# Six more pairs of zero products on TensorE in the first context group's maxima, and one output copy earlier on ScalarE

## The edit

The list of `warm` operations becomes a stream of its own, `z`, with 20 entries instead of 14. The first 14 keep their places. The other six go to sequence 0's first context group: three ahead of the shift rows `t`, and one each behind three of the following `m` tiles. The output copy `y` of self-attention's second sequence, group 1, stood behind two more key tiles (`k`) and moves ahead of them, since each new `warm` waits until the sums in the bank have been copied out.

```diff
-        u=[("warm", "z", 0, n) for n in range(WARM)] + [("sums", *tile) for tile in tiles],
+        u=[("sums", *tile) for tile in tiles],
+        z=[("warm", "z", 0, n) for n in range(WARM)],
...
-WARM = 14
+WARM = 20
...
-auuuuuuuaavmdduuubvimmummkuuuttdkrsmsmxxuummssyxtmxkrstqkuduxmyxssdrsxmmuumyuuxyrm00t0m000sxm0mvsvti0mx0stxs0d
-vmxymmuumkmuumkxmsmksmtmxkysmmsmxuxeuqmmmyuumtyxmmss11uxmsuxmsumxxs1smmsupx0msmuxxxxumsxumms1smuumtsmmsuxdmxus
+azzzzzzzaavmddzzzbvimmzmmkzzzttdkrsmsmxxuummssyxtmxkrstqkuduxmyxssdrsxmmuumyuuxyrm00t0m000sxm0mvsvti0mx0stxs0d
+vmxymmuumkmuumkxmsmyksmzzztmxksmzmsmzsmzxuxeuqmmmyuumtyxmmss11uxmsuxmsumxxs1smmsupx0msmuxxxxumsxumms1smuumtsmmsu
...
                 if name == "warm":
                     if ("queries4", "s", 0, 0) in PLAN[:PLAN.index(op)]:
                         pe.wait_ge(o_zeroed, 1)
+                    at_least(pe, o_copied, earlier(op, "o_copy"))
                     for _ in range(2):
                         mm(ps[:, O_BANK, S:2 * S], zeros[:, 0:P], zeros[:, 0:S], start=True, stop=True)
```

More of the change, by code:

```diff
@@ L155, in streams @@
         o=[(name, "e", b, 0) for b in range(B) for name in ("sum_t", "stat3", "rstd3", "apply3", "out")])
-WARM = 14
+WARM = 20
 ORDER = """
-auuuuuuuaavmdduuubvimmummkuuuttdkrsmsmxxuummssyxtmxkrstqkuduxmyxssdrsxmmuumyuuxyrm00t0m000sxm0mvsvti0mx0stxs0d
-vmxymmuumkmuumkxmsmksmtmxkysmmsmxuxeuqmmmyuumtyxmmss11uxmsuxmsumxxs1smmsupx0msmuxxxxumsxumms1smuumtsmmsuxdmxus
[L163 to L167, removed]
+azzzzzzzaavmddzzzbvimmzmmkzzzttdkrsmsmxxuummssyxtmxkrstqkuduxmyxssdrsxmmuumyuuxyrm00t0m000sxm0mvsvti0mx0stxs0d
+vmxymmuumkmuumkxmsmyksmzzztmxksmzmzsmzxuxeuqmmmyuumtyxmmss11uxmsuxmsumxxs1smmsupx0msmuxxxxumsxumms1smuumtsmmsu
+xdmxusmsxum11xuyvmssumusmuuxx1xxmssu1mmssmmusxxxm1vvumxtxxxxumssmuumsxumsumsu1smsmuumsumsumssyxxmmeeeuumxxsume
+eseexxuxx1msmuxtmxxxxssmyuumsumsumssmuxumxsuxxmssxxmmuuxxmsumsusmutmssxmuuxxwxywxxmsxdxuxxxxxsmuusmsumsuwmsuxm
+sumssmmuumssmuumuumss2tmswwwmxusmusmu2sxxxsmuusmwwyusxxmusmsxxxumx2xxmussmxuxuwmsusmutxxumysxxxwsmwwuumss2umsu
+smusu2msuxxu2smsumsumsuxxwxxmxxss222txxuu2uxss2uss222uuwwsyusususuxsuxsxx22usuxsu2222xxsxuuux33wxxyh3332h33hhh
+hh33333hhhhhhhhh333hhh3hh33hh33hhhhh3hhhhhhhhhohhhoohhhhhhhhhhhhhhhhooooooo
 """
```

## The program it belongs to

```python
# D=128, H=16 heads of 8, S=256 query rows, 1601 context rows, E=8, FF=512
def _attn(q_in, k_in, v_in, wq, bq, wk, bk, wv, bv, wo, bo, causal):
    Q = (q_in @ wq + bq).reshape(Bq, Sq, H, HD)
    Kp = (k_in @ wk + bk).reshape(Bq, Sk, H, HD)
    V = (v_in @ wv + bv).reshape(Bq, Sk, H, HD)
    scores = jnp.einsum('bqhd,bkhd->bhqk', Q, Kp) / jnp.sqrt(jnp.float32(HD))
    if causal:
        scores = jnp.where(mask, scores, -jnp.inf)
    a = jax.nn.softmax(scores, axis=-1)
    o = jnp.einsum('bhqk,bkhd->bqhd', a, V).reshape(Bq, Sq, Dm)
    return o @ wo + bo

x = _layernorm(x + _attn(x, x, x, ..., True), ln1_g, ln1_b)
x = _layernorm(x + _attn(x, ctx, ctx, ..., False), ln2_g, ln2_b)
x = _layernorm(x + _moe(x, ...), ln3_g, ln3_b)
```

## Where the time went without the edit

| | us |
|---|---|
| time, median of 3 runs (301.19 to 301.53) | 301.2 |
| the profiled execution's own time | 300.83 |
| its span, first to last instruction of the slowest core (core 3) | 299.3 |
| spans of the eight cores | 295.6 to 299.3 |
| busy PE / DVE / ACT / POOL on core 3 | 266.1 / 226.2 / 205.1 / 117.3 |

### Its profile

How to read it: one execution, slowest core, us unless ns; L and a number is a source line. 1 busy time by engine, 2 the same in 40 slices (tenths; PEclk the granted TensorE clock), 3 DMA queues, 4 the chain that set the end, 5 groups by cost and what they waited for, 6 DMA issues and landing times.

```text
span 299.3 us, 8640 instructions; the slowest of 8 cores (295.6 to 299.3 us)
## 1 busy us (share of the span) xinstructions
PE 266.1 (89%) x2717; PEld 147.2 (49%) x2717; DVE 226.2 (76%) x471; ACT 205.1 (69%) x311; POOL 117.3 (39%) x192
## 2 busy tenths in 40 slices
PE   7779888888998999999899999999888889989980
PEld 4544446523243443433343334334323779979970
DVE  2776547587768899889899999888556676888873
ACT  3435864647146778788788968999998747967750
POOL 8035631339570103101001488485694273320322
PEclk9999999998559999999999999999999979999997
DMA  6912137005517940000000033222110000000001
GB/s 171 318 35 72 40 68 152 9 0 121 129 34 159 193 102 2 3 2 1 3 2 2 10 99 106 75 70 72 38 35 5 1 3 0 0 2 2 2 0 35
DMA packets 11626, 16.28 MB, mean 54 GB/s; under 512 B 2864, under 2 KB 6832, under 8 KB 11584
## 3 DMA queue, kind: packets, MB, share of 16 engines
q1 hardware_dynamic: 11440, 15.58, 20.5%
q10 hardware_dynamic: 144, 0.16, 0.2%
HBM read 13.01 MB, written 2.72 MB: 53 GB/s over the span
## 4 chain that ended last, share of the span: by engine, by line
PE 66%; DVE 11%; issue 11%; ACT 6%; POOL 2%; DVEq 1%; ACTq 0%; POOLq 0%
PE ps L593 18%; PE ps L631 12%; PE ps L546 9%; DVE m_raw_c L1078 3%; PE ps L655 3%; PE ps L648 2%; PE ps L712 2%; ACT pt L908 2%; PE ps L800 2%; PE ps L704 2%; PE ps L787 2%; PE ps L786 2%; PE ps L785 2%; PE ps L802 1%; PE ps L801 1%
## 5 line engine op out<-in xcount | busy, mean ns | idle before, releaser
L908 ACT ACTIVATE pt<-ps 128x1024 f32<-128x1024 f32 (+1 forms) x120 | 115.2, 997 | 27.5 <-PE ps L593 12.0
L1078 DVE TENSOR_REDUCE m_raw_c<-ps 128x1 f32<-128x512 f32 x192 | 121.1, 684 | 16.3 <-PE ps L631 13.8
L593 PE MATMUL ps<-pt,vc 128*9 128x256 f32 (+1 forms) x832 | 61.5, 384 | 0.4 <-ACT pt L908 0.2
L631 PE MATMUL ps<-kx,qx 64*128 64x512 bf16 x192 | 52.7, 397 | 5.4 <-DVE m_raw_c L1078 1.7
L546 PE MATMUL ps<-qx,kx 64*128 64x256 bf16 (+1 forms) x416 | 41.2, 274 | 2.4 <-ACT pt L908 1.6
L1308 POOL TENSOR_TENSOR m_top<-mx,one 128x8 bf16<-128x8 f32 x16 | 3.3, 208 | 83.1 <-DVE mx L1098 56.1
L631 PEld LDWEIGHTS ps<-kx,qx 64*128 64x128 bf16 x192 | 15.1, 94 | 39.7 <-issue 36.5
L838 ACT ACTIVATE ht<-ps,wc 128x256 f32<-128x256 f32 x64 | 25.7, 473 | 12.7 <-PE ps L787 12.7
L546 PEld LDWEIGHTS ps<-qx,kx 64*128 64x128 bf16 (+1 forms) x416 | 17.9, 95 | 21.5 <-issue 18.2
L593 PEld LDWEIGHTS ps<-pt,vc 128*9 128x9 f32 (+1 forms) x832 | 14.5, 89 | 23.8 <-issue 19.7
L1355 POOL TENSOR_TENSOR acc<-acc,scaled 128x256 f32<-128x256 f32 x14 | 10.7, 766 | 28.9 <-DVE scaled L1207 28.9
(11 more groups left out here) (182 smaller groups left out, 442.1 us busy)
## 6 DMA issues: line engine op xcount, KB each, us to landing
stage<-in_w SPq DMA_DIRECT2D x16, 256.0 KB, 2.8
kx<-ck_scr SPq DMA_DIRECT2D x16, 150.1 KB
ck_scr<-k_part SPq DMA_DIRECT2D x18, 128.0 KB, 3.0
kx<-ck_scr SPq DMA_DIRECT2D x16, 100.1 KB
ctx_t<-in_ctx SPq DMA_DIRECT2D x6, 256.0 KB, 6.8
kx<-ck_scr SPq DMA_DIRECT2D x16, 50.0 KB
rows<-in_rows SPq DMA_DIRECT2D x1, 512.0 KB, 7.2
sel<-in_sel SPq DMA_DIRECT2D x1, 384.0 KB, 4.4
```

The source lines that it names most:

```text
L593: last = mm(o_ps[32 * h:32 * h + VC, q0:S], v[0:r, kt, hg * HPG + h, :], p[0:r, hd, j * nq:(j + 1) * nq], start=(kt == 0), stop=(kt == per ...
L631: last = mm(bank(op, hd), qx[b][own, 2 * g + j, qt * P:(qt + 1) * P], kx[b][own, 2 * g + j, c * BANK:(c + 1) * BANK], start=True, stop=True)
L908: av(pt[k % PT][0:r, :, 0:w], slot_banks(n)[0:r, :, 0:w], ACT.Exp, scale=SCALE).then_inc(exped, 1)
L1078: rmax(raw[:, c:c + 1], bank(op, hd), AX.X).then_inc(emptied(op, hd), 1)
```

## Timing with the edit

Faster: a run takes 0.76% less time than it did.

| | before | after |
|---|---|---|
| time, median, us | 301.37 (in this comparison) | 298.73 |
| ratio after / before, 95% interval | | 0.9924, 0.9904 to 0.9945 |
| spans of the eight cores in the profiled execution, us | 295.6 to 299.3 | 293.5 to 297.5 |
| the profiled execution's own time, us | 300.83 | 299.18 |

By the medians the kernel became 2.6 us faster (301.37 - 298.73); the ratio gives 2.3 us, with an interval of 1.7 to 2.9.

The account below looks back on a forecast made before the run. PE and DVE alternating around the first context group's maxima bound the kernel, then PE at low clock. Gain 299.3 - 295.8 = 3.5 us, less 0.2 (products) and 0.3 (spread), is 3.0; 301.2 - 3.0 = 298.2 us, range 297.0 to 301.6.

Parts of the forecast that it names:

- PE, not DVE, is what is slow in that span: After the clock falls, 72 to 90 us on core 3: a pair of 256-column products takes 0.61 us instead of 0.38.
- The six products fit the 0.99 us hole and take 0.82 us; all added work costs 0.2 us: PE's idle time before the shift rows at 71.06 us holds six zero products; all added work costs 0 to 0.6 us.
- Moving the output copy is off the path: Self-attention's output copy, moved ahead, delays a key copy by under 0.4 us, harmless since the keys' consumer comes much later.
- The slowest core ends near 296.3 us, so the gain is 3.0 us: Whole kernel: if all cores keep their clock, the slowest drops from 299.3 to near 296.3 us, gaining 3.0 us.
- the term of 0.3 us for the spread of the cores: Whole kernel: 0.3 us taken off the 3.5 us between cores 3 and 0, as allowance for differences among cores.
- the 295.8 us that the sum started from: Core 0's whole span before the change, at clock 0.986, subtracted from core 3's 299.3 us to give 3.5 us.
- The products may only move the fall: Rival: half clock moves to the next group's maxima, one core in eight being enough; 301.9 us; chance of slower 0.17.

## Looking back

### Why the prediction was right, and which of its terms were mis-sized

**The cause.** The gain comes from TensorE's granted clock, which no longer stays at half speed on the slowest cores. Before, PE sat idle for 0.99 us near 71 us, until DVE had taken its maxima out of a PSUM bank. From about 73 us on, the granted clock of some cores then was 0.50 (1.2 GHz) for up to 17 us. Core 3 needed 33.52 us instead of 28.98 us from the shift rows behind that wait to those of the second context group, and the slowest core sets the time. Six 256-column zero products in that wait leave 0.38 us of idle time, and with all twelve added the long fall is gone: of 200 core spans before, 41 had a mean clock under 0.968, with a mean of 299.5 us, and such a core was in 23 of 25 executions; of 152 after, none had, and neither had any of 80 with the twelve products and the output copy left in its old place. With these six products alone the kernel took 298.33 us beside 301.09 us of the kernel before, a ratio of 0.9924 as with all twelve, and 2 of 80 core spans were under 0.968. With all twelve only 8 columns wide it took 301.43 us, though they delayed the shift rows by the same 0.16 us as the wide ones, and with the output copy moved and no product 301.03 us, both as before. The Trainium skill ("TensorE: Matmul & The Clock Gate", section "A second HAM failure mode: psum-queue depth-cycling") tells of a kernel whose PE idles briefly between groups of matmuls as it cycles through PSUM banks, and so swings between the two clock levels; the 0.99 us wait for a bank and the clock of 0.50 after it agree with that.

**"PE, not DVE, is what is slow in that span."** Right. Over the same work of the kernel before, PE's busy time was 30.64 us on core 3, which fell, and 24.90 us on core 0, which did not; DVE's was 25.77 and 25.40 us.

**"The six products fit the 0.99 us hole and take 0.82 us; all added work costs 0.2 us."** The first part held (0.83 us measured). The cost held too as far as rows show it. From the score block ahead of the idle time to the second context group's shift rows it was 101.13 - 70.75 = 30.38 us on core 0 of before and 100.83 - 70.25 = 30.58 us on core 3 of after, both at full clock there: 0.2 us. In the whole span it does not show: cores without any fall, but for the last few us at half clock that every core has, take 294.1 us in both kernels.

**"Moving the output copy is off the path."** Right: moved alone, it gave a ratio of 1.0007 (0.9982 to 1.0032).

**"The slowest core ends near 296.3 us, so the gain is 3.0 us."** Right in direction, too high in size: the gain is 2.6 us by the medians and 2.3 by the ratio, with an interval of 1.7 to 2.9. The step that missed is the term of 0.3 us for the spread of the cores: the slowest core averaged 297.1 us, 1.3 us above the 295.8 us that the sum started from. It took the removal of the long fall for the removal of nearly all slow clock. Two shorter falls stay, and in each of the 19 executions after some core had a mean clock under 0.9905: one near 84 us, worth 1.3 us (30.24 against 28.98 us from mark to mark), and one near 240 us in the expert products, worth 1.5 us (32.36 against 30.88 us). A core with both should take about 294.1 + 1.3 + 1.5 = 296.9 us. The slowest span averaged 297.1 us after and 299.4 us before. A better term stood in the kernel before: core 0, taken there as the undisturbed one at 295.8 us, already had a fall near 240 us in it, and a row of that stretch would have shown it.

**"The products may only move the fall."** The time did not come to the 301.9 us that was given for it, but two of the eight cores in the profile after fall near 84 us, for about 3.4 us at half clock on core 0, where the long fall lasted 17. In the profile before, the five cores at full clock after 84 us show no fall there, and three were still in the long one. The added products are not needed for it: with the output copy moved and no product added, a core that had kept its clock near 73 us was at 0.70 and 0.50 in 82 to 86 us. Whether they make it more frequent is open. The profiled cores with this fall and none near 73 us all have mean clocks of 0.979 to 0.981; of the core spans at 0.978 or more, those under 0.984 are 14 of 92 before, 52 of 152 after, and 14 of 78 with only the six products ahead of the shift rows.

What stays open: which idle time opens the fall near 84 us; no kernel was run on that. The zero products after 75 us do not prevent it, since it is there with and without them. Nor was a kernel run with products ahead of 70 us. That they have to stand in this wait is shown against later places only; more work a little earlier may do as well.

### What to carry to other kernels

Look at the granted clock stretch by stretch and for every core before costing idle time on PE: here an idle time of 0.99 us, hidden in a wait for DVE, was followed by up to 17 us at half clock and cost the core 4.5 us. Throw-away products cost little where PE waits in any case (0.2 us for all twelve here), but here they had to be real work in the right wait: the six ahead of the shift rows brought all of the gain, six a few us later at most shortened the fall, and 8-column ones did nothing. When the time is the maximum over eight cores, size the gain by what the slowest of eight will still meet, not by the best core seen; a fall in 20% of the core spans was met by some core in 23 of 25 executions.

### What the runs showed that was not expected

- Half clock costs far less than half the time. Core 3 of before was down for about 17 us (0.80 in 72 to 74 us, 0.50 in 74 to 90, 0.93 in 90 to 92) and lost 4.5 us by it; core 0 of after was down for about 3.4 us (0.57 and 0.58 in 84 to 88 us) and lost 1.3. The Trainium skill ("TensorE: Matmul & The Clock Gate", section "Terms") prices such a stretch at about its length times one minus the clock's share, which makes an estimate of 8.5 us for 17 us. The trace disagrees: 4.5 us. Over the same work of the kernel before, from the shift rows near 71 us to the second context group's, PE was busy for 30.64 us on core 3 and for 24.90 us on core 0, which kept its clock, so its work grew by 5.7 us only; and its idle time shrank from 4.0 to 2.9 us, so that 4.6 us were left.
- The same program on eight cores falls on some and not on others, and on other cores in the next execution: before, 17% of the core spans had a mean clock of 0.9905 or more and took 294.1 us on average, while 20% were under 0.968 and took 299.5. The idle time near 71 us was 0.99 us on core 0, which kept its clock, and on core 3, which lost it.
- Weight loads and 8-column products in the idle time near 71 us did not keep the clock: with them 32% of the core spans were under 0.968.
